# State space layer computed in two halves of the sequence, first loads reordered, check of the MLP weights placed later

## The chip, the cores and the metric

The kernel runs on one core of one Trainium2 chip. The metric is the time of one execution in microseconds (us) as the device gives it; the median of three runs of the kernel before is 909.01 us. The profile is of one further execution.

## The reference

Six layers act on x of 2048 tokens by 128 features, all in float32. `_layernorm` has no weights.

```python
x = L0_attn_x                                        # (1, 2048, 128)
x = x + 0.5 * moe(_layernorm(x))                     # router to 8 experts, top 1, 128x128 each
x = x + ssm(_layernorm(x))                           # below
x = x + 0.5 * moe(_layernorm(x))
x = x + 0.5 * mlp(_layernorm(x))                     # 128 -> 512 -> 512 -> 512 -> 128, ternary weights
x = x + attention(_layernorm(x))                     # 16 heads of 8, causal, rope
x = x + 0.5 * mlp(_layernorm(x))

def ssm(x):
    xn = norm(x) * ln_g + ln_b
    x_proj, z = split(xn @ W_in.T + b_in);  z = silu(z)
    dt = clip(exp(log_dt), 1e-4, 1);  A_bar = exp(-exp(A_log) * dt)        # (128, 16)
    B_proj = x_proj @ W_B.T * dt.mean()                                     # (2048, 16)
    x_mean[t, s] = sum over u <= t of B_proj[u, s] * mean over d of A_bar[d, s] ** (t - u)
    y = (x_mean @ W_C.T + D_skip * x_proj) * z
    return y @ W_out.T + b_out + x
```

## The kernel before

**Tiling.** The 2048 tokens are 16 tiles of 128 (NT), taken in four chunks of 512 (NC = 4, TPC = 4 tiles a chunk). Chunk c goes through the first mixture of experts (stages stats, aggr, apply, turn, logits, bias to gate, then expert, mix and sum for each of its four tiles) and the front of the state space layer (norms outer and inner, affine, proj, zgate, bscale, which writes Bt). A tile of a mixture is two banks of PSUM: for each, one bf16 matmul at L1500 that adds the biases from ebparts and a float32 one at L1501 (two records).

**The long convolution.** It is cut into tiles of 128 tokens: conv_in (L1540) brings each tile's input to the state at its end, with 16 columns, one per tile, for each of the 16 states s; a scan on VectorE (L1321) carries the state over the tiles; conv_out (L1549, L1550) adds the product inside a tile (toep) and what the carried state gives (powers). All of it takes the whole sequence at once: conv_in waits for the last chunk's bscale, conv_out waits for the scan, and every chunk's tail (unmirror, mixc, skip, gated, ssmout) waits for conv_out. Then the second mixture follows, chunk by chunk. Each float32 matmul stands as two records in the trace, so conv_in is 32 and conv_out 64.

**Bias split.** The experts' biases are split into three bf16 parts in ebparts (stage ebias, ScalarE L965 and VectorE L1211, five steps that wait for one another). The first expert matmul waits for all three.

**Weight check.** ScalarE rounds the 5632 columns of the MLP's weights (stage round, L1052, waits for the load of fraw), GpSimd and VectorE compare in eleven pieces (lowpart, L906 and L1340), after which SyncE copies fraw to fw (reload, L817), which the MLP needs; a flag goes to the TensorE stream. This must be over before the first MLP matmul (glu, L1594).

**What sets the order.** `make_plan` asks for stages in an order (`add`, `run`, `wave`: a wave takes one segment of each entry in each turn, and entry n joins at its start turn, LAG = 6 turns apart for the chunks). `settle` then writes every engine's instruction stream: it walks through time with the costs and the predecessors of `stage_jobs`, and gives an engine that is free the job asked for first among those that are ready. Streams are fixed at build time; an engine whose next instruction waits does nothing else. `barrier` ends the head (all before the first MLP), and two more barriers follow. Loads are not known to these costs: before, a load counts as landed at time 0.

**First loads.** SyncE issues x of chunk 0, ident, router_w, expert_wT, x of chunks 1 to 3, the weights of the state space layer and of the attention, and mlp_w, one after the other with no wait. ScalarE's queue issues rows (all 3336 columns, to all partitions), cols and the index tables at the start.

## Time and profile before

| | |
|---|---|
| median of three runs | 909.01 us (905.22 to 909.78) |
| the profiled execution's own time | 909.35 us |
| its span | 907.5 us |
| TensorE matmuls busy | 818.8 us (90%) |
| VectorE busy | 649.9 us (72%) |
| ScalarE busy | 518.8 us (57%) |
| GpSimd busy | 178.1 us (20%) |
| first MLP matmul (L1594) starts | 202.36 us |

The head is what lies before 202.36 us; it is the part whose order is changed. Then come the first MLP, the attention and the second MLP. Times in the rows are microseconds from the span's start.

### The profile page before, as it was taken

Reading aid. Unit: us, or ns where it says so; the run is one execution under the profiler, and the core shown is the slowest. Engines: PE = TensorE matmul, PEld = TensorE weight load, DVE = VectorE, ACT = ScalarE, POOL = GpSimd, SP = SyncE. Lnnn points to the kernel's source line nnn. Section 1 sums busy time; section 2 is a strip of 40 time slices with the busy share of each in tenths; the row PEclk is TensorE's granted clock in tenths of the full one; section 3 lists DMA queues with packets and bytes.
Section 4 is the critical chain, followed back from the end, with each engine's and each line's share of the span. In section 5 each row is a group of like instructions: output and inputs, shape, how many; then the busy total and the mean of one; then the engine's idle time right before and its main releaser. Section 6 shows DMA issues by size and latency. Waiting matters only on the chain.

```text
span 907.5 us, 14144 instructions
## 1 busy us (share of the span) xinstructions
PE 818.8 (90%) x4642; PEld 419.3 (46%) x4642; DVE 649.9 (72%) x1569; ACT 518.8 (57%) x1040; POOL 178.1 (20%) x230
## 2 busy tenths in 40 slices
PE   1598698979979999799999999999999998889998
PEld 1343495536757644334443333333333332247776
DVE  4479827887384689779899988899888881037463
ACT  2463202437656545356665676665667677748675
POOL 3356521573044113102100000000000000003030
PEclk9998559989989989879999999999999999999999
DMA  8001040010003611301300000000000000000000
GB/s 279 36 3 46 0 128 1 1 47 5 1 1 92 157 40 38 90 6 31 85 14 14 1 14 15 1 14 2 14 1 1 1 2 1 1 1 2 25 3 24
DMA packets 17173, 28.17 MB, mean 31 GB/s; under 512 B 3337, under 2 KB 14105, under 8 KB 16409
## 3 DMA queue, kind: packets, MB, share of 16 engines
q1 hardware_dynamic: 15202, 25.11, 9.6%
q10 hardware_dynamic: 864, 1.84, 0.6%
q8 instruction: 49, 0.80, 0.4%
q14 instruction: 34, 0.28, 0.1%
q0 software_dynamic: 1024, 0.13, 0.1%
HBM read 19.85 MB, written 4.21 MB: 27 GB/s over the span
## 4 chain that ended last, share of the span: by engine, by line
PE 80%; DVE 7%; issue 4%; ACT 4%; DMA 2%; SPq 2%; POOL 1%; DVEq 0%; ACTq 0%; POOLq 0%
PE psum L1594 17%; PE psum L1704 15%; PE psum L1687 14%; PE psum L1666 14%; PE psum L1501 5%; ACT prob L1142 2%; PE psum L1650 2%; PE psum L1689 1%; PE psum L1668 1%; DVE xn L1204 1%; DVE mpart L1424 1%; PE psum L1500 1%; PE psum L1483 1%; DMA fraw<-in_mlp_w 1%; DMA qs_early<-mrow 1%
## 5 line engine op out<-in xcount | busy, mean ns | idle before, releaser
L1142 ACT ACTIVATE prob<-psum 128x512 f32<-128x512 f32 (+3 forms) x640 | 301.8, 536 | 167.3 <-PE psum L1687 93.2
L1424 DVE TENSOR_REDUCE mpart<-psum 128x1 f32<-128x512 f32 (+3 forms) x640 | 348.7, 601 | 48.8 <-PE psum L1668 34.9
L1704 PE MATMUL psum<-prob,vaug 128*9 128x512 f32 (+3 forms) x1280 | 152.9, 537 | 0.2 <-DVE cu L1451 0.2
L1594 PE MATMUL psum<-hidH,fw 128*128 128x512 f32 x288 | 118.0, 410 | 4.2 <-issue 3.7
L1594 PE MATMUL psum<-hidL,fw 128*128 128x512 f32 x288 | 115.0, 399 | 0.0
L1400 DVE TENSOR_TENSOR hidL<-fg,hidH 128x512 fp32r<-128x512 f32 x64 | 45.1, 708 | 62.0 <-ACT hidH L1103 62.0
L1687 PE MATMUL psum<-qs_early,ks_early 74*128 74x512 bf16 (+3 forms) x224 | 81.4, 376 | 6.7 <-DMA qs_early<-mrow 6.2
L1666 PE MATMUL psum<-ks_early,qs_early 72*128 72x512 bf16 (+1 forms) x224 | 78.3, 373 | 3.9 <-DVE mpart L1424 1.9
L1666 PE MATMUL psum<-ks_early,qs_late 72*128 72x512 bf16 (+1 forms) x224 | 78.8, 358 | 0.1
L1687 PE MATMUL psum<-qs_late,ks_early 74*128 74x512 bf16 (+3 forms) x224 | 73.7, 358 | 2.3 <-ACT prob L1142 1.9
L1501 PE MATMUL psum<-mw,XT 128*128 128x512 f32 x128 | 69.4, 625 | 0.0
L1594 PEld LDWEIGHTS psum<-hidH,fw 128*128 128x128 f32 x288 | 54.7, 190 | 21.0 <-issue 8.2
L1101 ACT ACTIVATE fg<-psum,cols 128x512 f32<-128x512 f32 x64 | 44.0, 687 | 31.4 <-PE psum L1594 31.4
L1594 PEld LDWEIGHTS psum<-hidL,fw 128*128 128x128 f32 x288 | 54.8, 190 | 13.5 <-issue 1.0
L921 POOL TENSOR_TENSOR hidL<-fg,hidH 128x512 fp32r<-128x512 f32 x24 | 31.2, 1304 | 150.7 <-ACT hidH L1076 150.6
L1668 PE MATMUL psum<-mask_qk,identb 128*128 128x128 bf16 x256 | 56.5, 223 | 0.0
L1689 PE MATMUL psum<-mask_kq,identb 128*128 128x128 bf16 x256 | 55.0, 222 | 0.0
L875 POOL TENSOR_TENSOR rstd<-vareps,neghalf 128x4 f32<-128x4 f32 x28 | 30.3, 1085 | 96.4 <-DVE vareps L1196 96.4
L1451 DVE COPY cu<-psum 128x512 f32<-128x512 f32 x16 | 10.9, 681 | 52.6 <-PE psum L1704 52.6
L1687 PEld LDWEIGHTS psum<-qs_early,ks_early 74*128 74x128 bf16 x224 | 22.3, 100 | 51.9 <-issue 28.7
L1483 PE MATMUL psum<-ident,xn 128*128 128x128 f32 x96 | 17.1, 313 | 30.0 <-DVE xn L1204 26.2
L1704 PEld LDWEIGHTS psum<-prob,vaug 128*9 128x9 f32 x1280 | 21.8, 88 | 48.1 <-issue 26.7
(168 smaller groups left out, 1228.7 us busy)
## 6 DMA issues: line engine op xcount, KB each, us to landing
fraw<-in_mlp_w SPq DMA_DIRECT2D x1, 2816.0 KB, 10.1
fw<-fraw SPq DMA_DIRECT2D x1, 2816.0 KB, 11.8
qs_early<-part_rows SPq DMA_DIRECT2D x24, 96.0 KB
ks_early<-part_rows SPq DMA_DIRECT2D x6, 384.0 KB
qs_late<-part_rows SPq DMA_DIRECT2D x24, 96.0 KB
ks_late<-part_rows SPq DMA_DIRECT2D x6, 384.0 KB
rope<-in_rope SPq DMA_DIRECT2D x8, 256.0 KB, 3.5
rows<-in_rows ACTq DMA_DIRECT2D x1, 1668.0 KB, 7.0
```

The lines of the kernel that those rows point to most:

```text
L921: e.tensor_tensor(hidL[:, 0, c % 2, ob, :], fg[:, gk, :], hidH[:, 0, c % 2, ob, :].bitcast(F32), ALU.subtract).then_inc(sem["keep_low"], 1)
L1101: e.activation(fg[:, gk, :], psum[:, b, :], ACT.Gelu, scale=col(f"h{k}_s", ob)).then_inc(read[b], 1)
L1142: e.activation(prob[:, slot, lo:CH], psum[:, b, lo:CH], ACT.Exp, scale=SCALE).then_inc(read[b], 1)
L1400: e.tensor_tensor(hidL[:, k % 2, c % 2, ob, :], fg[:, gk, :], hidH[:, k % 2, c % 2, ob, :].bitcast(F32), ALU.subtract).then_inc(sem["hid_l ...
L1424: e.tensor_reduce(mpart[:, s % 2, hh, t, k:k + 1], psum[:, b, 0:n], AX.X, ALU.max).then_inc(read[b], 1)
L1501: e.matmul(psum[:, b, :], XT[:, c, tcol(t)], mw[:, CH * h:CH * (h + 1)], start=False, stop=True).then_inc(filled[b], 1)
L1594: m = e.matmul(psum[:, b, :], wt, act, start=i == 0, stop=i == n - 1)
L1666: i = e.matmul(psum[:, b, 0:n], qs[s % QS][0:KR, hh, tcol(t)], ks[k][0:KR, h, 0:n], start=True, stop=k != c)
L1668: i = e.matmul(psum[:, b, n - P:n], identb[:], mask_qk[:], start=False, stop=True)
L1687: i = e.matmul(psum[:, b, lo:CH], ks[k // TPC][:, h, tcol(k % TPC)], qs[s % QS][:, hh, lo:CH], start=True, stop=not diag)
L1689: i = e.matmul(psum[:, b, lo:lo + P], identb[:], mask_kq[:], start=False, stop=True)
L1704: i = e.matmul(psum[32 * hh:32 * hh + DK + 1, b, lo:CH], vaug[:, k, G * g + hh, :], prob[:, slot, lo:CH], start=k == 0, stop=last, skip_gr ...
```

## The change

The sequence is taken in two pieces of two chunks. `conv_in`, `scan` and `conv_out` get a piece number; the product with toep becomes a stage of its own, which does not wait for the scan. Each block has 8 columns for each state where it had 16. U and H get one more column at the front of each state, which carries the first piece's end state into the second (one more copy on VectorE), and U is cleared at the start by GpSimd. The plan asks for chunks 0 and 1 with the parameters, then piece 0's convolution, chunks 2 and 3, the tails and second mixtures of chunks 0 and 1, piece 1's convolution, the tails and second mixtures of chunks 2 and 3, and last the check of the weights. LAG is 10.

SyncE waits for x of chunk 0 before it issues expert_wT and x of chunk 1, for expert_wT before the next loads, and for the state space weights before those of the attention and mlp_w. ScalarE waits for x of chunk 0 before it issues its loads, and rows is loaded in two parts: the 1160 columns of router_b, expert_b and b_out first, those of log_dt and A_log on SyncE behind x. TensorE's first wait no longer includes expert_wT. The plan now counts loads by the times in LANDING, and the costs of some stages, among them those of the attention (max, score, value, evict), are other numbers.

```diff
-LAG = 6
+LAG = 10
+BIAS_N = ROW["log_dt"][0]
+PIECES = 2
+CPP = NC // PIECES
+JP = NT // PIECES
+LANDING = {"x0": 5, "x1": 12, "x2": 16, "x3": 17, "first": 6, "experts": 12, "rows": 11, "params": 18, "cols": 11, "ssm": 20, "mlp": 38}
...
-              "conv_in": lambda: [(PE, 4500, [(SCA, ("decays",))] + [(DVE, ("bscale", c)) for c in chunks])],
-              "scan": lambda: [(SCA, 500, [(PE, ("conv_in",))], 0, [("conv_in", 0)]), (DVE, 700, [(SCA, key), (GPS, ("skew",))])],
-              "conv_out": lambda: [(PE, 8500, [(DVE, ("scan",)), (SPQ, ("skew",))] + powers), (SCA, 500, [(PE, key)], 0, [key + (0,)])],
-              "round": lambda: [(SCA, 4900, [])],
+    if stage in ("conv_in", "toeplitz", "scan", "conv_out"):
+        p, = a
+        landed = [(DVE, ("bscale", c)) for c in range(CPP * p, CPP * (p + 1))]
+        return {"conv_in": lambda: [(PE, 3500, [(SCA, ("decays",)), *landed])],
+                "toeplitz": lambda: [(PE, 3500, [(SPQ, ("skew",)), *landed])],
+                "scan": lambda: [(SCA, 450, [(PE, ("conv_in", p))], 0, [("conv_in", p, 0)]),
+                                 (DVE, 900, [(SCA, key), (GPS, ("skew",))] + ([(DVE, ("scan", p - 1))] if p else []))],
+                "conv_out": lambda: [(PE, 3500, [(PE, ("toeplitz", p)), (DVE, ("scan", p))]), (SCA, 450, [(PE, key)], 0, [("toeplitz", p, 0)])]}[stage]()
+              "round": lambda: [(SCA, 4900, [("in", "mlp")])],
...
-        return [(PE, 30 + 0.43 * n + (70 if k == s // NG else 0), [(SPQ, ("loadq", s)), (SPQ, ("loadk", k)), *behind]),
-                (DVE, 1.05 * n + 110, [(PE, key)] + ([(DVE, ("tops", s - 2))] if s >= 2 else []), 0, [key + (0,)])]
+        return [(PE, 4 + 0.42 * n + (59 if k == s // NG else 0), [(SPQ, ("loadq", s)), (SPQ, ("loadk", k)), *behind]),
+                (DVE, 1.04 * n + 147, [(PE, key)] + ([(DVE, ("tops", s - 2))] if s >= 2 else []), 0, [key + (0,)])]
...
+def conv_steps(p):
+    return [("conv_in", (p,), (ANY,)), ("toeplitz", (p,), (ANY,)), ("scan", (p,), ()), ("conv_out", (p,), ())]
...
-    plan.wave([(LAG * c, moe_steps(0, c) + front_steps(c)) for c in range(NC)] + [(1, split_steps()), (2 * LAG, param_steps())])
-    plan.wave([(0, [[("conv_in", (), (ANY,))], [("scan", (), ())], [("conv_out", (), (ANY,))]]), (0, check_steps())])
     mlp = {c: iter(mlp_steps(0, c, ANY)) for c in range(NC)}
-    plan.wave([(LAG * c, tail_steps(c) + moe_steps(1, c) + ([next(mlp[c]) for _ in range(MLP_IN - 1)] if c < 2 else [])) for c in range(NC)])
+    first = [moe_steps(0, c) + front_steps(c) for c in range(NC)]
+    later = [tail_steps(c) + moe_steps(1, c) + ([next(mlp[c]) for _ in range(MLP_IN - 1)] if c < 2 else []) for c in range(NC)]
+    plan.wave([(1, split_steps())] + [(LAG * c, first[c]) for c in range(CPP)] + [(2 * LAG, param_steps())])
+    for p in range(PIECES):
+        plan.run(conv_steps(p))
+        plan.wave([(LAG * n, segments) for n, segments in enumerate(first[CPP * (p + 1):CPP * (p + 2)])])
+        plan.wave([(n, segments) for n, segments in enumerate(later[CPP * p:CPP * (p + 1)])])
+    plan.wave([(0, check_steps())])
...
-            e.dma_start(mw[:], dram["expert_wT"]).then_inc(sem["ld_first"], 16)
-            for c in range(1, NC):
+            e.wait_ge(sem["x_in0"], 16)
+            e.dma_start(mw[:], dram["expert_wT"]).then_inc(sem["ld_experts"], 16)
+            e.dma_start(X[:, tile_rows(1), :], xin[:, tile_rows(1), :]).then_inc(sem["x_in1"], 16)
+            e.wait_ge(sem["ld_experts"], 16)
+            for c in range(2, NC):
                 e.dma_start(X[:, tile_rows(c), :], xin[:, tile_rows(c), :]).then_inc(sem[f"x_in{c}"], 16)
+            e.dma_start(rows[:, BIAS_N:NROW], dram["rows"][:, BIAS_N:NROW].broadcast_to((P, NROW - BIAS_N))).then_inc(sem["ld_params"], 16)
...
+            e.wait_ge(sem["ld_ssm"], 80)
             e.dma_start(wide[:], dram["wide"].rearrange("k p d -> p k d")).then_inc(sem["ld_att"], 16)
...
-            e.dma_start(rows[:], dram["rows"].broadcast_to((P, NROW))).then_inc(sem["ld_rows"], 16)
+            e.wait_ge(sem["x_in0"], 16)
+            e.dma_start(rows[:, 0:BIAS_N], dram["rows"][:, 0:BIAS_N].broadcast_to((P, BIAS_N))).then_inc(sem["ld_rows"], 16)
...
+                if p:
+                    e.wait_ge(sem["scan"], p)
+                    e.tensor_copy(U[:, p, :, 0:1], H[:, p - 1, :, JP:JP + 1]).then_inc(sem["state"], 1)
+                    e.wait_ge(sem["state"], p)
+                e.tensor_tensor_scan(H[:, p, :, :].rearrange("p s j -> p (s j)"), carry[:].rearrange("p s j -> p (s j)"),
+                                     U[:, p, :, :].rearrange("p s j -> p (s j)"), 0.0, ALU.mult, ALU.add).then_inc(sem["scan"], 1)
...
-                    i = e.matmul(psum[:, b, NT * s:NT * (s + 1)], decay[:, s, :], Bt[:, s, :], start=True, stop=True)
+                    i = e.matmul(psum[:, b, JP * s:JP * (s + 1)], decay[:, s, :], Bt[:, s, JP * p:JP * (p + 1)], start=True, stop=True)
...
+            def toeplitz(p):
+                for s in range(S):
+                    e.matmul(psum[:, b, JP * s:JP * (s + 1)], toep[:, s, :], Bt[:, s, JP * p:JP * (p + 1)], start=s == 0, stop=False, skip_group_check=True)
...
+            def conv_out(p):
+                for s in range(S):
+                    i = e.matmul(psum[:, b, JP * s:JP * (s + 1)], powers[:, s, 0:P], H[:, p, s, 0:JP], start=False, stop=s == S - 1, skip_group_check=True)
```

## Rows read from the trace of the kernel before

**Rows 1.** The page in 40 slices of 22.7 us: busy tenths, granted clock.

```profile
PE   1598698979979999799999999999999998889998
...
PEclk9998559989989989879999999999999999999999
```

**Rows 2.** Stretches: length, PE, PEld, DVE, ACT, POOL busy, clock, DMA, GB/s.

```profile
32.60:42.00 9.40, 9.33 (x20) 4.97 (x21) 5.80 (x19) 2.09 (x7) 4.43 (x6) 1.00 0.00 1
42.00:81.00 39.00, 37.59 (x124) 16.94 (x122) 32.09 (x144) 23.77 (x70) 23.34 (x45) 1.00 0.09 28
81.00:114.00 33.00, 21.94 (x61) 12.45 (x60) 30.11 (x97) 7.80 (x13) 19.82 (x23) 0.57 0.00 0
114.00:137.00 23.00, 20.79 (x96) 20.63 (x96) 4.24 (x8) 0.93 (x2) 3.99 (x4) 0.50 0.44 126
137.00:154.00 17.00, 15.26 (x90) 10.13 (x91) 11.32 (x39) 3.23 (x7) 2.08 (x2) 0.90 0.00 1
154.00:195.40 41.40, 39.69 (x145) 20.33 (x143) 36.00 (x163) 16.39 (x51) 22.90 (x46) 1.00 0.00 1
195.40:202.40 7.00, 1.10 (x9) 0.90 (x9) 4.78 (x21) 1.97 (x5) 5.75 (x9) 0.72 0.27 93
...
400.00:740.00 340.00, 338.79 (x2339) 129.18 (x2338) 308.58 (x611) 224.26 (x469) 19.71 (x28) 1.00 0.05 14
```

**Rows 3.** The timeline, bias split to first expert matmul: start, length, instruction, wait.

```profile
7.78 1.16 ACT L965 ACTIVATE ebparts<-rows 128x1152 bf16<-128x1152 f32 x1 [2.42 <-DMA rows<-in_rows]
...
13.02 1.35 DVE L1211 TENSOR_TENSOR rows<-rows,ebparts 64x1152 f32<-64x1152 f32 x1
...
14.41 1.16 ACT L965 ACTIVATE ebparts<-rows 64x1152 bf16<-64x1152 f32 x1 [3.46 <-DVE rows L1211]
...
17.22 1.35 DVE L1211 TENSOR_TENSOR rows<-rows,ebparts 32x1152 f32<-32x1152 f32 x1
...
26.53 4.90 ACT L1052 ACTIVATE fw<-fraw 128x5632 fp32r<-128x5632 f32 x1 [8.26 <-DMA fraw<-in_mlp_w]
31.45 1.16 ACT L965 ACTIVATE ebparts<-rows 32x1152 bf16<-32x1152 f32 x1
...
32.67 0.61 PE L1500 MATMUL psum<-ebparts,partsel 128*128 128x512 bf16 x1 [9.39 <-ACT ebparts L965]
```

**Rows 4.** Loads: KB each, us to landing; the wait for x.

```profile
rows<-in_rows ACTq DMA_DIRECT2D x1, 1668.0 KB, 7.0
...
rope<-in_rope SPq DMA_DIRECT2D x8, 256.0 KB, 3.5
...
fw<-fraw SPq DMA_DIRECT2D x1, 2816.0 KB, 11.8
...
11.50 0.87 DVE L1187 BATCH_NORM_STATS2 stats<-X 128x6 f32<-128x128 f32 x4 [11.50 <-DMA X<-in_x]
```

**Rows 5.** The timeline of TensorE, expert matmuls early and later.

```profile
34.77 0.63 PE L1500 MATMUL psum<-ebparts,partsel 128*128 128x512 bf16 x1
...
72.44 0.38 PE L1500 MATMUL psum<-ebparts,partsel 128*128 128x512 bf16 x1
...
73.51 0.38 PE L1500 MATMUL psum<-ebparts,partsel 128*128 128x512 bf16 x1
```

**Rows 6.** The timeline: matmuls with few columns, and the copy of the weights.

```profile
80.71 1.04 PE L1518 MATMUL psum<-wbT,XP 128*128 128x16 f32 x8 [1.41 <-ACT XP L997]
...
111.71 1.73 PE L1518 MATMUL psum<-wbT,XP 128*128 128x16 f32 x8
...
114.28 6.98 PE L1540 MATMUL psum<-Bt,decay 128*128 128x16 f32 x32 [0.83 <-DVE Bt L1287]
...
118.36 0.59 SPq L817 DMA_DIRECT2D fw<-fraw  x1
```

**Rows 7.** Groups by line and shape, 400 to 800 us, attention.

```profile
L1424 DVE TENSOR_REDUCE mpart<-psum 128x1 f32<-128x512 f32 x397 | 253.2, 681 | 16.1 <-PE psum L1666 9.3 <-PE psum L1668 5.2
L1142 ACT ACTIVATE prob<-psum 128x512 f32<-128x512 f32 x421 | 222.4, 601 | 92.0 <-PE psum L1687 76.0 <-PE psum L1689 11.8 <-PE psum L1704 3.3
```

More of the change, by code:

```diff
@@ L218, in stage_jobs @@
         if stage == "stats":
-            before = {"moe1": [], "outer": [(GPS, ("sum", 0, c, t)) for t in range(TPC)], "inner": [(DVE, ("apply", "outer", c))],
+            before = {"moe1": [("in", f"x{c}")], "outer": [(GPS, ("sum", 0, c, t)) for t in range(TPC)], "inner": [(DVE, ("apply", "outer", c))],
                       "moe2": [(DVE, ("ssmout", c))], "mlp1": [(GPS, ("sum", 1, c, t)) for t in range(TPC)],
@@ L231, in stage_jobs @@
             free = [(PE, ("down", *user))] if user else []
-        return [(PE, 650, [(DVE, ("apply", which, c)), *free])]
+        return [(PE, 550, [(DVE, ("apply", which, c)), ("in", "first"), *free])]
     if stage in ("logits", "bias", "top", "shift", "rank", "best", "pick", "gate"):
@@ L246, in stage_jobs @@
         before = plan.half_before[a]
-        return [(PE, 2200, [(SCA, ("logits", layer, c))] + [(SCA, ("ebias", r)) for r in range(EBIAS)]),
+        return [(PE, 2180, [(SCA, ("logits", layer, c)), ("in", "experts")] + [(SCA, ("ebias", r)) for r in range(EBIAS)]),
                 (SCA, 1200, [(PE, key), (DVE, ("gate", layer, c))] + ([(GPS, ("sum", *before))] if before else [])),
@@ L267, in stage_jobs @@
     powers = [(SCA, ("powers", n)) for n in range(S // 2)]
-    chunks = range(NC)
     if stage == "ebias":
         r, = a
-        return [(SCA, 1300, [(DVE, ("ebias", r - 1))] if r else [])] + ([(DVE, 1400, [(SCA, key)])] if r + 1 < EBIAS else [])
+        return [(SCA, 1200, [(DVE, ("ebias", r - 1))] if r else [("in", "rows")])] + ([(DVE, 1400, [(SCA, key)])] if r + 1 < EBIAS else [])
     if stage == "powers":
@@ L385, in late_jobs @@
         free = [(PE, ("value", *plan.tiles[tile - PR // G]))] if tile >= PR // G else [("phase", 1)]
-        return [(PE, 30 + 0.43 * n + (70 if k >= TPC * c else 0), [(GPS, ("rows", s)), *behind] + [(SPQ, ("ones", q)) for q in range(c + 1)]),
-                (SCA, 0.83 * n + 110, [(PE, key)] + free, 0, [key + (0,)])]
+        return [(PE, 4 + 0.42 * n + (59 if k >= TPC * c else 0), [(GPS, ("rows", s)), *behind] + [(SPQ, ("ones", q)) for q in range(c + 1)]),
+                (SCA, 0.845 * n + 169, [(PE, key)] + free, 0, [key + (0,)])]
     if stage == "value":
@@ L392, in late_jobs @@
         after = [(DVE, ("evict", s - 1))] if s and not k else []
-        return [(PE, 60 + 1.95 * n, [(SCA, ("score", s, k, hh)) for hh in range(G)] + [(SCA, ("val", k // TPC)), *behind, *after])]
+        return [(PE, 55 + 1.86 * n, [(SCA, ("score", s, k, hh)) for hh in range(G)] + [(SCA, ("val", k // TPC)), *behind, *after])]
     if stage == "evict":
         s, = a
-        return [(DVE, 650, [("phase", 1), (PE, ("value", s, TPC * (s // NG + 1) - 1))] + ([(PE, ("finish", s - 1))] if s else []))]
+        return [(DVE, 690, [("phase", 1), (PE, ("value", s, TPC * (s // NG + 1) - 1))] + ([(PE, ("finish", s - 1))] if s else []))]
     if stage == "finish":
@@ L1532, in krow_in, with conv_in @@
                 e.matmul(psum[0:1, b, :], meanw[:, 0:1], powers[:, 4 * q:4 * q + 4, 1:P + 1], start=True, stop=True).then_inc(filled[b], 1)
-            def conv_in():
-                (b, f), (bt, ft) = place["conv_in", 0], place["zgate", NC - 1, 0]
+            def conv_in(p):
+                b, f = place["conv_in", p, 0]
                 e.wait_ge(read[b], f)
                 e.wait_ge(sem["decays"], 1)
-                e.wait_ge(read[bt], ft + 1)
+                for c in range(CPP * p, CPP * (p + 1)):
+                    bt, ft = place["zgate", c, 0]
+                    e.wait_ge(read[bt], ft + 1)
@@ L1546, in conv_out @@
                 e.wait_ge(sem["k_in"], 16)
-                e.wait_ge(sem["scan"], 1)
+                for c in range(CPP * p, CPP * (p + 1)):
+                    bt, ft = place["zgate", c, 0]
+                    e.wait_ge(read[bt], ft + 1)
                 for s in range(S):
-                    e.matmul(psum[:, b, NT * s:NT * (s + 1)], toep[:, s, :], Bt[:, s, :], start=True, stop=False)
-                    i = e.matmul(psum[:, b, NT * s + 1:NT * (s + 1)], powers[:, s, 0:P], H[:, NT * s:NT * (s + 1) - 1], start=False, stop=True)
+                    e.matmul(psum[:, b, JP * s:JP * (s + 1)], toep[:, s, :], Bt[:, s, JP * p:JP * (p + 1)], start=s == 0, stop=False, skip_group_check=True)
```

56 lines of the change are left out of this document (30 added, 26 removed).

## The prediction

> **What bounds the kernel now.** I read the page first: TensorE is near 9 tenths in most slices, with a hole at the start and a granted clock of 5 tenths in the fifth and sixth slice [rows 1]. From 400 to 740 us TensorE is busy 338.8 of 340 us [rows 2]: another order of the same attention work has nothing to gain there. So the change is decided in the head, and that I read by stretch, then in the timeline at the seams.
>
> The head has five parts [rows 2, 3].
> - To 32.67 us TensorE waits for the third split of the biases. ScalarE's stream holds the rounding of the MLP weights ahead of that split, and the rounding waits until 26.53 us for its 2816 KB load. VectorE had handed over the split's input at 17.22 + 1.35 = 18.57 us.
> - 32.6 to 81 us: TensorE 46.9 of 48.4 us busy, with the first mixture.
> - 81 to 114 us: VectorE 30.1 of 33 us busy with the fronts, TensorE 21.9, its granted clock 0.57, mostly the 1.2 GHz level.
> - 114 to 154 us: the convolution and the first tails. VectorE works 4.2 of the first 23 us. The clock is 0.50 (1.2 GHz) to 137 us, then 0.90.
> - 154 to 195.4 us: the second mixture, TensorE 39.7 of 41.4 us at 2.4 GHz. Then 7.0 us go from the last turn through the barrier to the first MLP matmul at 202.4.
>
> VectorE and TensorE are thus each full in their own stretches and idle in the other's.
>
> **The start.** Before, x of chunk 0 was there at 11.50 us, behind rows and much else; rows (1668 KB) took 7.0 us [rows 4]. Now SyncE issues x alone at the same place, with only 68 KB beside it. The nearest row is a 256 KB load in 3.5 us [rows 4]: 0.8 + 3.5 = 4.3 us. Then the short part of rows (580 KB) starts beside expert_wT and x of chunk 1, together with the index tables about 1.5 MB. Bounds for its landing are 3.5 us (as the 256 KB load) and 7.0 us (as the whole of rows); I take 6.0, since other loads run beside it: 10.4 us. The split follows: ScalarE 1.16, VectorE 1.35, 1.16, 1.35, 1.16 us [rows 3], 6.2 in sum, with four hand-overs of some 0.1: 17.0. VectorE has stats and apply of chunks 0 and 1 between, as it had before (its second step waited there): + 0.8. First expert matmul at **17.8 us**, 14.9 earlier. Bounds: 14.5 us (landing after 3.5, nothing between), and 19.8 us, when the old chain only loses the rounding (18.57 + 1.16 + 0.1). What is late next is expert_wT, issued at about 5 us: even with the 7.0 us of the longer load it is there at 12.
>
> For the x load, the Trainium skill (DMA: Bandwidth & Descriptors, "Anatomy of one DMA — SWDGE (gpsimd) path") gives a fixed 2.0 us plus bytes over 436 GB/s; by it, as an estimate, x would be there after 2.6 us and the start 0.9 us earlier than my sum. The row of 3.5 us is this chip's own, on the queue in question, and holds other loads beside it, so I keep it.
>
> The waits added on SyncE hold back x of chunks 2 and 3 (needed only after two mixtures' norms), parameters, state space weights and mlp_w. Nothing of these is asked for before some 20 us, and the rounding is placed from 38 us on. These cost nothing on the path. ScalarE's loads stand behind its wait for x, and so does everything else in its stream; its first work needs rows anyway.
>
> **TensorE's work after the start.** Because the rest of the head becomes a pool from which both engines can be fed, I sum work at 2.4 GHz. From [rows 2], each stretch's busy time by its clock: 9.3 at the slow pace, as a pair of matmuls recurs after 2.10 us at 32.67 and 34.77 against 1.07 at 72.44 and 73.51 [rows 3, 5], though the clock column reads 1.00 there: 4.7. Then 37.6; 21.9 x 0.57 = 12.5; 20.8 x 0.50 = 10.4; 15.3 x 0.90 = 13.7; 39.7. Sum 118.6.
> - Added matmuls: 96 records become 192 (six blocks of 32 where there were three). The eight-column form is not in the trace. A block of 32 with 16 columns took 6.98 us at 0.50, and its weight loads are as many, so I take no gain from fewer columns. Eight such matmuls took 1.73 us at 0.50 and 1.04 at full clock [rows 6]; a block at full clock is therefore 6.98 / 1.66 = 4.2 by the ratio and 3.5 by halving. I take 3.8: three more blocks, + 11.4 (bounds 10.5 and 12.6; nothing if columns counted, and + 20.9 if they run at 0.50).
> - The first 9.4 us run at the slow pace again: + 4.7.
> - One turn with logits of chunk 1 was done before 32.6 us and now lies behind the start: + 1.6.
> Together **136.3 us**.
>
> VectorE: the stretches give 124.3 us from 32.6 to 202.4 and some 10 of what stood ahead of it; the second scan, the copy and the longer rows add about 1 (a scan of the old size was under 1 us). Against TensorE's 136 it is no longer the bound, if both are fed at once.
>
> **How full can TensorE be?** Where work abounded it was 96% busy (37.6 of 39, 39.7 of 41.4). The new order has the second mixtures of chunks 0 and 1 (a fourth of the head's expert work) to lay beside the fronts of 2 and 3, where TensorE had 11 idle us and the low clock. Against full use: a chunk's chain of norms, with GpSimd between, is serial; ScalarE's rounding, 4.9 us, now falls among experts that need it for eviction; after piece 1's convolution the tails and norms of chunks 2 and 3 have little beside them, some 8 us; and the streams are fixed by estimated costs. I take 90%: 136.3 / 0.90 = 151.4 us, last expert matmul at 17.8 + 151.4 = 169.2 us, where it was 195.4. The 7.0 us to the MLP stay. Difference **- 26.2 us**.
>
> **The rest.** The check of the weights is asked for last. Before, the copy to fw was issued at 118.36 and took 11.8 us, long hidden. Now it must be issued by about 176.2 - 12.4 = 163.8 us. The eleven comparisons are 0.7 us each on VectorE and fit its gaps, so no cost, but the cover is thinner. The attention's costs in the plan are nearer the rows (1.04 x 512 + 147 = 679 against 681 measured, 0.845 x 512 + 169 = 602 against 601 [rows 7]); TensorE is full there, so 0, with 3 us either way.
>
> Against the profiled execution's own 909.35 us: 909.35 - 26.2 = 883.2. The median of the runs is 0.3 lower. I predict **883 us**.
>
> **Rivals.**
> 1. Only the start is won: the two engines stay out of step, the doubled matmuls and in-order streams eat the overlap. For it: two serial tail phases where there was one. Against: VectorE's 19 idle us at 114 to 137. 909.35 - 14.9 = 894 (892 to 904 with TensorE at 85 to 79%).
> 2. TensorE is fed nearly without a break, 96 to 100%: 17.8 + 142.0 or 136.3, so 874 to 868. For it: VectorE's total is smaller. Against: the end of the head, where only chunks 2 and 3 remain.
> 3. The copy of the weights becomes the last wait: if the last comparison falls at the head's end, 169.2, the copy lands at 169.2 + 12.4 = 181.6 instead of a start at 176.2: 5.4 late, 889. For it: lowest place in the order. Against: before, pieces were also done in a VectorE that was 9 tenths full.
> 4. Slower than before: the clock. With gaps of a few us while VectorE led (81 to 114 us) TensorE fell to 1.2 GHz, and stayed there through 23 us that were 90% busy. The new order spreads such serial chains over the head and has twice the small matmuls, 6.98 us a block at that level. A stretch of L us on TensorE's path at 1.2 GHz leaves L/2 of work undone; beyond L = 52 the 26.2 us are gone, and at L = 80 the time is 883 + 40 = 923. For it: before, 56 us were at the low level. Against: there is far more filler. The Trainium skill (TensorE: Matmul & The Clock Gate, "HAM oscillation — how this bites in real kernels") says that idle gaps put the clock back to half; by it, as in [rows 2] after 81 us, each of the new valleys could start such a stretch.
> 5. The greedy order comes out no better at all than before and gives the start back in stalls: 909.
>
> **How the numbers follow.** Forecast (85 to 95%, 875 to 892): 0.45. Rival 1: 0.22. Rival 2: 0.17. Rival 3: 0.08. Rival 4: 0.05. Rival 5: 0.03. The forecast's own range reaches into 1 and 2 for 8 in 10: 868 (100%) to 902 (80%: 17.8 + 170.4 = 188.2, 7.2 earlier). What is left out is rivals 4 and 5 and the outer parts of 1 and 2. A measurement can tell about 0.5%, 4.5 us, from no change: faster than 904.5 in 0.92, the same 0.03, slower than 913.5 in 0.05.
>
> **What would show it.** The start: the first L1500-like matmul at 15 to 20 us, with no rounding between the splits. The convolution: six blocks of 32, each under 4.2 us, at a granted clock near 1; 7 us each would be rival 4. The pool: VectorE above 8 tenths with no slice near 0 between 20 and 165 us. The end of the head: first MLP matmul near 176 us, waiting for the barrier and not for fw. After it, the same length as before, 705 us from first MLP matmul to the end of the span, within 3. I am wrong in the main if the head ends before 165 or after 188 us, or if what follows it moves by more than 5.

## The result, and the profile after

The changed kernel takes 945.42 us in the median (941.04 to 950.96), the kernel before, on the same chip, 909.39. The ratio is 1.040, 95% interval 1.036 to 1.045: **slower by 36 us, where 26 us faster was predicted**, and outside the range of 868 to 902. The profiled execution spans 941.2 us (907.5 before) at a mean granted clock of 0.922 (0.947). In two of the kernels below, e8 and e12, three and four of the ten runs lay more than 1.5% above the fastest one, at lower clocks; the medians of the others are 905.5 and 905.8 us.

The page, in 40 slices of 23.5 us (as [rows 1]):

```profile
PE   1889899779979899599999999999999999879998
...
PEclk9997777689989989689996999999899999989999
```

TensorE is busy from the second slice on, as planned. What [rows 1] doesn't have are the sixes and sevens in the clock of the first third, and further on a six in the 22nd slice and an eight in the 29th, where it had nines.

The start (as [rows 3]; start, length, instruction, wait):

```profile
9.57 0.17 DVE L1384 TENSOR_SCALAR glu_s<-cols 128x4 f32<-128x4 f32 x1 [9.57 <-DMA cols<-in_cols]
...
9.91 0.86 DVE L1214 BATCH_NORM_STATS2 stats<-X 128x6 f32<-128x128 f32 x4
...
14.99 0.60 ACT L995 ACTIVATE XT<-psum 128x512 f32<-128x512 f32 x1 [6.83 <-PE psum L1515]
15.48 1.15 ACT L990 ACTIVATE ebparts<-rows 128x1152 bf16<-128x1152 f32 x1
...
18.06 1.16 ACT L990 ACTIVATE ebparts<-rows 64x1152 bf16<-64x1152 f32 x1 [1.23 <-DVE rows L1238]
...
20.84 1.16 ACT L990 ACTIVATE ebparts<-rows 32x1152 bf16<-32x1152 f32 x1 [1.36 <-DVE rows L1238]
...
22.09 0.59 PE L1533 MATMUL psum<-ebparts,partsel 128*128 128x512 bf16 x1 [4.51 <-issue]
```

The rounding is gone from between the splits. But the first split starts at 15.48 us behind the eviction of chunk 0's transpose, that waits for the norm, and the norm stands on VectorE behind `glu_s`, the scale factors of the MLP, which wait for the load of cols until 9.57 us. x was there at 3.7.

The head by stretch (as [rows 2]: length; PE, PEld, DVE, ACT, POOL busy; clock, DMA, GB/s):

```profile
22.00:60.00 38.00, 34.70 (x107) 15.69 (x108) 30.07 (x125) 25.71 (x56) 19.27 (x34) 0.96 0.21 79
60.00:80.00 20.00, 16.91 (x92) 11.05 (x90) 17.03 (x64) 7.97 (x24) 13.10 (x20) 1.00 0.17 53
80.00:97.00 17.00, 17.00 (x70) 14.77 (x70) 9.83 (x36) 1.03 (x3) 6.70 (x9) 0.50 0.00 0
97.00:110.00 13.00, 11.46 (x55) 6.10 (x53) 9.13 (x32) 4.89 (x10) 5.68 (x9) 1.00 0.00 1
110.00:136.00 26.00, 22.36 (x92) 16.97 (x93) 17.18 (x63) 4.68 (x10) 8.94 (x9) 0.61 0.05 14
136.00:153.00 17.00, 17.00 (x65) 8.91 (x63) 7.64 (x31) 4.01 (x13) 2.02 (x5) 1.00 0.51 149
153.00:182.00 29.00, 23.61 (x109) 18.81 (x109) 19.45 (x81) 5.64 (x15) 12.43 (x24) 0.60 0.00 1
182.00:203.00 21.00, 20.12 (x58) 9.26 (x58) 12.62 (x53) 8.18 (x25) 9.90 (x22) 0.91 0.00 1
```

From 22.1 to 203 us TensorE is busy 163.2 of 180.9 us, 90%. Each stretch's busy time by its clock gives 133.3 us of work at full clock; the other 29.8 busy us are what the low clock cost (8.5 at 80 to 97, 8.7 at 110 to 136, 9.4 at 153 to 182). In [rows 2] the same sum from 32.6 to 195.4 us is 21.4. VectorE, above 8 tenths to 165 us by the prediction, is below 8 tenths in seven of the eight.

The convolution's blocks (as the block of [rows 6]):

```profile
76.27 3.63 PE L1575 MATMUL psum<-Bt,decay 128*128 128x8 f32 x32
79.76 6.73 PE L1586 MATMUL psum<-Bt,toep 128*128 128x8 f32 x32
86.34 6.97 PE L1592 MATMUL psum<-H,powers 128*128 128x8 f32 x32
...
122.66 5.23 PE L1575 MATMUL psum<-Bt,decay 128*128 128x8 f32 x32
...
150.48 3.63 PE L1586 MATMUL psum<-Bt,toep 128*128 128x8 f32 x32
153.97 5.92 PE L1592 MATMUL psum<-H,powers 128*128 128x8 f32 x32
```

A block takes 3.5 us at full clock (76.27 to 79.76) and 7.0 at half, and the clock falls inside the second, with TensorE 100% busy. Only two of the six blocks are under the 4.2 us that the prediction gave. The second piece's last two blocks run only at 150 to 160 us, behind the second mixtures of chunks 0 and 1.

Other falls of the clock follow waits of TensorE for VectorE:

```profile
112.00 0.27 PE L1614 MATMUL psum<-ebparts,partsel 128*128 128x128 bf16 x1 [3.54 <-DVE YT L1364]
...
176.90 1.08 PE L1515 MATMUL psum<-ident,xn 128*128 128x128 f32 x4 [3.77 <-DVE xn L1231]
```

Read in steps of 3 us, some 21 us of what the low clock cost lie in the blocks and just behind them (78 to 99, 123 to 135 and 153 to 171 us), and some 10 behind waits (45 to 51, 111 to 122 and 174 to 186 us).

The first MLP matmul comes at 207.38 us (202.36 before), 5.0 later. The first one of the second MLP comes at 844.62 (811.09); between them lie the first MLP and the attention, together 28.5 us longer. The attention's first product comes 102.6 us after the first MLP matmul (102.2 before), so the loss is in the attention. The rest is alike (96.6 and 96.4 us). The stretch between the two MLPs' first matmuls, first of the kernel before, then of the changed one:

```profile
202.36:811.09 608.73, 580.07 (x3713) 261.12 (x3713) 457.46 (x940) 383.98 (x774) 69.50 (x76) 0.97 0.09 25
```

```profile
207.38:844.62 637.24, 599.82 (x3712) 265.98 (x3713) 460.68 (x940) 380.29 (x774) 68.80 (x76) 0.94 0.09 24
```

The instructions are the same. TensorE stands 37.4 us in place of 28.7, + 8.8; the other + 19.8 are busy time, nearly all of it from a lower clock: 580.07 x 0.97 = 563 and 599.82 x 0.94 = 564 us at full clock. The time is lost where TensorE runs out of rows of maxima (changed kernel, TensorE's timeline, then the stretches):

```profile
382.59 0.39 PE L1708 MATMUL psum<-ks_early,qs_early 72*128 72x512 bf16 x1 [0.72 <-DVE mpart L1456]
...
395.70 0.61 PE L1729 MATMUL psum<-qs_early,ks_early 74*128 74x512 bf16 x1 [8.59 <-DMA qs_early<-mrow]
```

```profile
384.00:396.00 12.00, 3.22 (x10) 0.82 (x11) 4.18 (x9) 0.00 (x0) 1.05 (x2) 0.50 0.49 97
396.00:402.00 6.00, 6.00 (x20) 2.63 (x19) 3.80 (x7) 4.26 (x8) 0.00 (x0) 0.50 0.00 0
...
504.00:512.00 8.00, 7.69 (x22) 3.06 (x23) 4.57 (x9) 4.56 (x8) 0.00 (x0) 0.50 0.05 20
512.00:520.00 8.00, 8.00 (x29) 2.29 (x31) 6.43 (x13) 1.57 (x3) 0.00 (x0) 0.50 0.00 0
```

The kernel before has the first gap too, with 5.49 us of waiting up to 385.52 where the changed one has 8.59. The second, at 501 to 504 us, is new, and 16 us at half clock follow it; a shorter stretch at half clock is at 664 to 670 us. The maxima themselves show why: VectorE's instructions of the maxima's line alone in 100 us of the attention, kernel before and changed (length, busy, count):

```profile
402.40:502.40 100.00, 81.38 (x151) 1.00 0.12 33
```

```profile
407.40:507.40 100.00, 74.38 (x137) 0.98 0.13 33
...
707.40:845.00 137.60, 60.95 (x106) 0.99 0.00 1
```

151 maxima in 100 us became 137, though each takes what it took; 106 are left for the last part, where before there were 68 after 702.4. VectorE isn't slower; it is given fewer. TensorE's stream shows the order itself: its products for maxima and then its products for scores in the same 100 us, kernel before and changed:

```profile
402.40:502.40 100.00, 48.65 (x151) 1.00 0.12 33
402.40:502.40 100.00, 41.22 (x129) 1.00 0.12 33
```

```profile
407.40:507.40 100.00, 43.33 (x138) 0.98 0.13 33
407.40:507.40 100.00, 37.35 (x122) 0.98 0.13 33
```

The maxima gain a lead of 22 on the scores before, and of 16 in the changed kernel, where at 504 us the row of maxima for the next scores comes 1.35 us too late.

### The profile page after: what moved, and what is told of

The parts are those of the page before. It is cut to its first block, busy times and chain, and to the rows that moved or that the text cites. A ratio compares the mean times of both kernels' runs of the same rounds, so it can differ in the third digit from the quotient of the medians.

```text
span 941.2 us, 14383 instructions
## 1 busy us (share of the span) xinstructions
PE 855.7 (91%) x4738; PEld 439.4 (47%) x4738; DVE 651.7 (69%) x1571; ACT 515.2 (55%) x1042; POOL 176.2 (19%) x231
## 4 chain that ended last, share of the span: by engine, by line
PE 77%; DVE 8%; issue 6%; ACT 4%; DMA 2%; POOL 2%; DVEq 0%; ACTq 0%; POOLq 0%
PE psum L1636 17%; PE psum L1746 15%; PE psum L1708 13%; PE psum L1729 13%; PE psum L1534 4%; ACT prob L1169 2%; DVE mpart L1456 2%; PE psum L1692 2%; PE psum L1731 1%; PE psum L1710 1%; DMA qs_early<-mrow 1%; DVE xn L1231 1%; PE psum L1515 1%; PE psum L1533 1%; DVE stats L1214 1%
## 5 line engine op out<-in xcount | busy, mean ns | idle before, releaser
L1169 ACT ACTIVATE prob<-psum 128x512 f32<-128x512 f32 (+3 forms) x640 | 297.7, 536 | 199.2 <-PE psum L1729 108.4
L1746 PE MATMUL psum<-prob,vaug 128*9 128x512 f32 (+3 forms) x1280 | 158.2, 546 | 0.2 <-DVE cu L1483 0.2
L1729 PE MATMUL psum<-qs_early,ks_early 74*128 74x512 bf16 (+3 forms) x224 | 79.5, 391 | 11.5 <-DMA qs_early<-mrow 9.9
L1708 PE MATMUL psum<-ks_early,qs_early 72*128 72x512 bf16 (+1 forms) x224 | 83.1, 397 | 6.0 <-DVE mpart L1456 3.9
L1708 PE MATMUL psum<-ks_early,qs_late 72*128 72x512 bf16 (+1 forms) x224 | 76.1, 359 | 0.3 <-DVE mpart L1456 0.3
L1729 PE MATMUL psum<-qs_late,ks_early 74*128 74x512 bf16 (+3 forms) x224 | 70.2, 359 | 4.0 <-ACT prob L1169 3.1
L1534 PE MATMUL psum<-mw,XT 128*128 128x512 f32 x128 | 71.4, 642 | 0.0
L1708 PEld LDWEIGHTS psum<-ks_early,qs_early 72*128 72x128 bf16 x224 | 22.0, 104 | 59.2 <-issue 37.0
L967 POOL DMA_DIRECT2D qs_early<-mrow x16 | 8.7, 545 | 212.8 <-DVE mrow L1475 212.8
L1729 PEld LDWEIGHTS psum<-qs_early,ks_early 74*128 74x128 bf16 x224 | 22.8, 104 | 43.8 <-ACT prob L1169 12.1
## 6 DMA issues: line engine op xcount, KB each, us to landing
fw<-fraw SPq DMA_DIRECT2D x1, 2816.0 KB, 12.1
```

The costliest lines, as they stand in the source:

```text
L1169: e.activation(prob[:, slot, lo:CH], psum[:, b, lo:CH], ACT.Exp, scale=SCALE).then_inc(read[b], 1)
L1534: e.matmul(psum[:, b, :], XT[:, c, tcol(t)], mw[:, CH * h:CH * (h + 1)], start=False, stop=True).then_inc(filled[b], 1)
L1708: i = e.matmul(psum[:, b, 0:n], qs[s % QS][0:KR, hh, tcol(t)], ks[k][0:KR, h, 0:n], start=True, stop=k != c)
L1729: i = e.matmul(psum[:, b, lo:CH], ks[k // TPC][:, h, tcol(k % TPC)], qs[s % QS][:, hh, lo:CH], start=True, stop=not diag)
L1746: i = e.matmul(psum[32 * hh:32 * hh + DK + 1, b, lo:CH], vaug[:, k, G * g + hh, :], prob[:, slot, lo:CH], start=k == 0, stop=last, skip_gr ...
```

## Experiments

Medians are of 4 to 10 runs each beside the kernel before on the same chip (909.3, 909.4, 911.0 and 911.5 us in the four groups of runs). e6 and e16, which don't compute the layer, ran once each.

**Which half of the change costs?** All of the attention's planned costs put back in the changed kernel, and put forward in the kernel before:

```
-(DVE, 1.04 * n + 147 ... (SCA, 0.845 * n + 169 ... (PE, 4 + 0.42 * n ... 55 + 1.86 * n ... (DVE, 690
+(DVE, 1.05 * n + 110 ... (SCA, 0.83 * n + 110 ... (PE, 30 + 0.43 * n ... 60 + 1.95 * n ... (DVE, 650
```

> The changed kernel with the planner's costs of the attention stages (max, score, value, evict) as they were before; nothing else differs. The changed kernel lost 28.7 us behind the first MLP matmul (733.8 us against 705.1) and 5.0 us ahead of it. Theory A, the new costs write a worse order of the attention: some 705 us behind the head, total 914 to 920 us. Rival B, the later part is slower because the head leaves the banks, the clock or the buffers in another state: total 940 to 948 us, the later part stays near 734.

> The kernel before with nothing changed but the planner's costs of max, score, value and evict, as in the change. Theory A: 932 to 942 us, the attention loses 22 to 29 us. Rival B: 905 to 914 us, no difference.

Measured: 919.9 us (ratio 1.010, 1.007 to 1.014) and 937.7 us (1.030, 1.025 to 1.035). The six planned numbers cost 25.5 us in one kernel and 28.3 in the other, everything else in the change some 10. That is more than the 5.0 us at the first MLP matmul above. The six kernels below whose head is planned as in the change (e1, e5, e9, e10, e13, e14) put that matmul at 206.3 to 211.7 us, the changed kernel at 207.4: one profile tells the head's length only within some 5 us.

**Which number?** The kernel with old costs, and in it ScalarE's, VectorE's, or TensorE's costs alone new.

> The changed kernel with the attention's old planned costs, except one: a score's eviction on ScalarE keeps the new 0.845 n + 169 ns (602 at 512 columns, the old cost is 535). Back to back, these evictions follow each other every 0.54 to 0.545 us in the trace of before, while one of them is recorded as 0.60 long. With all old costs the kernel took 919.9 us, with all new ones 945.4. Theory A1 (the plan holds ScalarE to be slower than it is, issues scores too late and the maxima too seldom; ScalarE has 640 of these evictions and is the nearest engine to TensorE in the attention): most of the 25 us come back with this one number, 935 to 945 us. Theory A2 (it is VectorE's cost of a maximum, or TensorE's, or no single one): 917 to 925 us.

> The changed kernel with the attention's old planned costs, except one: a score's maximum on VectorE keeps the new 1.04 n + 147 ns (679 at 512 columns, the old cost is 648; back to back they follow each other every 0.60 us). All old: 919.9 us; all new: 945.4; ScalarE's eviction alone new: 917.7. Theory A3 (the damage comes from VectorE's cost: its stream holds the maxima, whose lag behind the scores is what TensorE waited for in the changed kernel): 935 to 945 us. Theory A4 (it comes from TensorE's lower costs, or only from all together): 916 to 923 us.

> The changed kernel with the attention's old planned costs, except TensorE's three: 4 + 0.42 n for a score or a maximum's product (219 at 512 columns in place of 250, its surcharge for the mask 59 in place of 70) and 55 + 1.86 n for a value product (1007 in place of 1058). Theory A4 (the plan holds TensorE to be faster than it is beside what surrounds a product, so it puts scores and maxima where TensorE is not yet there, and the rows of maxima asked for ahead run out): 935 to 945 us. Theory A3 (VectorE's cost): 916 to 923 us. If neither this nor the run with VectorE's cost moves, the damage needs them together.

Measured: 917.7, 929.0 and 940.5 us (1.010, 1.019 and 1.033; each within 0.004). ScalarE's is innocent, against A1. VectorE's costs 9 us and TensorE's 20.6, so each engine has a part: A4's range is met by TensorE's costs, but 929.0 lies outside both theories' ranges for VectorE's. TensorE's new 219 ns for a score is nearer to its pace (0.22 us from one to the next), and does the most harm. What lines the kernels up is the planned TensorE work of a score over that of its maximum, where a score's work is two products and a fourth of a value product: 764/648 = 1.18 old, 1.125, 1.065, and 690/679 = 1.016 all new.

**Is it the ratio?** All costs new but VectorE's at 600 ns (690/600 = 1.15); all costs old but VectorE's at 752 (764/752 = 1.016):

```
-(DVE, 1.04 * n + 147    (e13)        -(DVE, 1.05 * n + 110    (e14)
+(DVE, 1.04 * n + 68                  +(DVE, 1.05 * n + 214
```

> The changed kernel as it is, all new costs, but a maximum on VectorE planned at 1.04 n + 68 ns, 600 at 512 columns: what it takes back to back in the trace, where 679 is what one alone takes. Planned TensorE work over VectorE work per score: 690/600 = 1.15. Theory R (the ratio decides: where the plan holds VectorE to be nearly as loaded as TensorE, it lets TensorE wait for maxima that on the chip come earlier, and orders the streams by waits that aren't there): 918 to 929 us, like the kernels of 1.18 (919.9) and 1.125 (929.0). Theory A4 (TensorE's new costs are themselves what hurts): 938 to 946 us.

> The changed kernel with the attention's old costs, but a maximum on VectorE planned at 1.05 n + 214 ns, 752 at 512 columns, so that the ratio is 764/752 = 1.016 as with all new costs, with TensorE's costs old. Theory R: 942 to 950 us, as the changed kernel (945.4). Theory A4: no worse than with VectorE's new cost alone, 925 to 933 us.

Measured: 920.3 us (1.011, 1.007 to 1.014) and 954.8 us (1.048, 1.045 to 1.052). One number of the changed kernel, put back to what VectorE takes back to back, returns all 25 us. And VectorE's number raised until the ratio is the change's, with TensorE's costs old, makes it worse than the change did. TensorE in the middle of the attention, e13 and then e14, beside 338.79 at 1.00 in [rows 2]:

```profile
400.00:740.00 340.00, 338.74 (x2334) 129.66 (x2336) 309.10 (x612) 222.10 (x465) 19.78 (x28) 0.99 0.05 14
```

```profile
400.00:740.00 340.00, 329.34 (x2097) 122.52 (x2098) 283.48 (x559) 195.23 (x415) 18.63 (x26) 0.94 0.05 14
```

e14 went beyond the 942 to 950 that the ratio gave: with the same ratio its VectorE is planned 11% slower still. So the ratio puts the kernels in order, and isn't the whole law; A4's 925 to 933 is out.

**The head: the loads alone, and the second piece's place.** e3 is the kernel before with the new loads, their landings in the plan and the late rounding. e4 is e1 with this:

```
 for p in range(PIECES):
     plan.run(conv_steps(p))
     plan.wave(... first[CPP * (p + 1):CPP * (p + 2)] ...)
-    plan.wave([(n, segments) for n, segments in enumerate(later[CPP * p:CPP * (p + 1)])])
+plan.wave([(n, segments) for n, segments in enumerate(later)])
```

> The kernel before with the loads of the change alone: order and waits of the loads, rows in two parts, load times in the plan, the rounding ready only when mlp_w is there. One convolution over the whole sequence, LAG 6, the old attention costs. Theory A of the start, the 10.6 us won at the first expert matmul (22.1 against 32.7) reach the end: 896 to 901 us. Rival B, the VectorE-bound fronts and the convolution take it back: 905 to 913 us.

> As the first of these runs, but the second piece's convolution is asked for ahead of the tails and second mixtures of chunks 0 and 1. In the changed kernel its last block ran at 154 to 160 us though its input was there 20 us before, and the tails of chunks 2 and 3 then stood alone. Theory A, this place in the order costs the head: first MLP matmul at 190 to 198 us instead of 207, total 8 to 16 us below the first run. Rival B, the head is held back by TensorE's low clock in the blocks and around them: within 4 us of the first run.

Measured: 908.0 us (0.999, 0.995 to 1.002) and 909.9 us (0.999, 0.996 to 1.002). The loads move the first expert matmul from 32.7 to 22.7 us, and the first MLP matmul stays at 203.0 (202.4): 10 us won at the start are given back. From the first expert matmul to 197 us, read in steps of 2 us, TensorE waits 24.3 us (18.2 in the kernel before, to 195.4) and loses 28.0 to the low clock (21.4). The second piece's early place brings 10 us over e1; the first MLP matmul, at 202.4 us, is later than the 190 to 198 that the expectation gave.

**The start, and one piece or two.** e7 is e4 with one dependency in the plan; e8 is e1 with one piece; e12 is e8 with that dependency:

```
-"scales": lambda: [(DVE, 500, [])]            (e7, e12)       -PIECES = 2     (e8, e12)
+"scales": lambda: [(DVE, 500, [("in", "cols")])]              +PIECES = 1
```

> The changed kernel with the old attention costs and the second piece of the convolution asked for ahead of the tails of chunks 0 and 1 (909.9 us), and besides that the plan is told that the scale factors of the MLP wait for the load of cols (it held them ready at time 0, so they stood first in VectorE's stream and held up the norm of chunk 0 until 9.57 us, and with it the first eviction on ScalarE, behind which the first split of the biases stood at 15.48). Both theories: the norm's statistics start at about 3.7 us and the first expert matmul comes at 17 to 18 us, as predicted for the change, instead of 22. Theory C1 (the head is worth what its start is worth): 5 us less, 905. Theory C2 (what TensorE gains at the start it loses again at the low clock before the barrier, as the kernel with the new loads alone did): 908 to 911, first MLP matmul within 1.5 us of 202.4.

> The changed kernel with the attention's old costs and the convolution in one piece (PIECES = 1): loads, order of asking and starting lags stay as changed, the tails of all chunks are asked for after the one convolution. In two pieces it took 919.9. Theory D1 (the second piece, asked for behind the second mixtures of chunks 0 and 1, and its three added blocks cost the 10 us): 908 to 912 us. Theory D2 (two pieces are worth their overlap, and the loss lies elsewhere in the new order, such as the tails started with a lag of one turn in place of six): 918 us or more.

> The kernel of 909.4 us (changed, old attention costs, convolution in one piece) with the scale factors waiting for cols in the plan. Theory D3 (two pieces bring nothing; only the loads and this wait do): 903 to 907 us, within 2 us of the 905.5 us of the version in two pieces with its second piece asked for early. Theory D4 (two pieces bring the overlap once the start is right): 908 to 910 us, 3 us or more behind it.

Measured: 905.5 us (0.994, 0.992 to 0.997), 909.4 (0.998, 0.995 to 1.001) and 907.9 (0.996, 0.992 to 1.000), the last two being medians of all ten runs. In e7 the chain is the one the prediction summed (e7's timeline):

```profile
3.77 0.87 DVE L1214 BATCH_NORM_STATS2 stats<-X 128x6 f32<-128x128 f32 x4 [3.77 <-DMA X<-in_x]
...
9.36 1.15 ACT L990 ACTIVATE ebparts<-rows 128x1152 bf16<-128x1152 f32 x1
...
15.75 1.16 ACT L990 ACTIVATE ebparts<-rows 32x1152 bf16<-32x1152 f32 x1 [1.36 <-DVE rows L1238]
...
17.01 0.59 PE L1533 MATMUL psum<-ebparts,partsel 128*128 128x512 bf16 x1 [5.55 <-ACT ebparts L990]
```

First expert matmul at 17.0 us, first MLP matmul at 197.6, 4.9 earlier than in e4: C1 holds, the start is worth what it is. One piece, asked for in this order, is 10.5 us or more faster than two as in the change (D1 against D2), and as fast as two with the second piece early: 905.8 us for e12 beside 905.5 for e7, which is D3's number. The profiles say why (TensorE's part of the head, e7 and then e12):

```profile
17.00:190.50 173.50, 161.57 (x630) 102.86 (x630) 116.61 (x458) 61.31 (x154) 74.47 (x124) 0.82 0.14 43
```

```profile
17.00:185.50 168.50, 138.18 (x528) 81.31 (x534) 117.56 (x463) 61.71 (x154) 75.72 (x125) 0.86 0.14 45
```

Two pieces do bring the overlap: TensorE waits 11.9 us in place of 30.3. But they pay for it with 11.7 us of added work, the three blocks, and with 29.6 us lost to the low clock in place of 17.9 (in steps of 2 us). The cost is above the gain. The 5 us between these two profiles aren't in the medians; e12's is its fastest run.

**The clock by itself.**

> Not the layer: TensorE alone, the output is a copy of x. 48 wide f32 matmuls (512 columns), then 6 blocks of 32 with 8 columns, 32 wide, 6 blocks of 32 with 16 columns, 32 wide, six times (a block of 8 columns, 4 wide), 32 wide, six times (a block of 8 columns, 8 wide), 32 wide, one block of 8 columns, 32 wide; no instruction waits for another engine. Theory B1 (blocks of few columns bring the granted clock down although TensorE never pauses): 1.00 in the wide stretches, 0.50 from within the first block rows on, a block going from 3.5 to 6.8 us, and the first wide ones after it still slow. Theory B2 (the clock falls only where TensorE waits; in the head it had gaps ahead of the blocks): the granted clock is 1.00 throughout after the first microseconds and every block takes 3.5 us.

> Not the layer: TensorE alone, the output is a copy of x. 32 wide f32 products between four stretches: sixteen times (4 of 8 columns, 4 wide); sixteen times (4 of 8, 2 wide); eight times (16 of 8, 8 wide); sixteen times (8 of 8, 2 wide). Theory B1 (short runs of few-column products with wide ones between keep the clock): granted clock 1.00 in the first stretch and over 0.9 in the second, and about 0.6 to 0.7 in the third, whose share of narrow work is the first one's times two in runs four times as long. Theory B3 (the share of narrow work in a stretch decides, whatever the length of its runs): the second and third alike, the fourth the lowest, near 0.5.

TensorE alone never waits, and yet (e6; length; PE and PEld busy, DVE, POOL; clock):

```profile
30.00:50.00 20.00, 20.00 (x48) 8.83 (x47) 0.00 (x0) 0.00 (x0) 1.00 0.00 1
...
52.00:54.00 2.00, 2.00 (x21) 2.00 (x20) 0.00 (x0) 0.00 (x0) 1.00 0.00 0
...
56.00:58.00 2.00, 2.00 (x11) 2.00 (x11) 0.00 (x0) 0.00 (x0) 0.50 0.00 0
...
62.00:90.00 28.00, 28.00 (x133) 28.00 (x133) 0.00 (x0) 0.00 (x0) 0.50 0.00 1
...
131.50:133.50 2.00, 2.00 (x6) 0.82 (x5) 0.00 (x0) 0.00 (x0) 1.00 0.00 0
...
165.00:234.00 69.00, 69.00 (x325) 69.00 (x324) 0.00 (x0) 0.00 (x0) 0.50 0.00 0
```

Wide products ran at 1.00; from 50.5 us the engine ran products of 8 columns, and by 56 us it was at 0.50 and stayed there for 70 us of them. With wide ones it came back. 16 columns did the same (165 to 234). e16, first stretch (runs of 0.95 us), third (3.6 us) and fourth (1.85 us, with the largest share of narrow work, half of the time):

```profile
50.00:80.00 30.00, 30.00 (x113) 16.85 (x112) 0.00 (x0) 0.00 (x0) 1.00 0.00 1
...
270.00:300.00 30.00, 30.00 (x99) 17.41 (x99) 0.00 (x0) 0.00 (x0) 0.77 0.00 1
...
330.00:360.00 30.00, 30.00 (x170) 21.50 (x168) 0.00 (x0) 0.00 (x0) 1.00 0.00 1
```

B1 holds in its direction and B3 falls: the fourth stretch, forecast lowest by B3, kept 1.00, and so did the second. Only the third stretch, with runs of 3.6 us and narrow products in a third of the time (0.77 above, 0.89 over the whole stretch from 205 to 290 us, where 0.6 to 0.7 was expected), dips, again and again to 0.50.

**Blocks cut in parts, in the layer.** e11 is e7 with every block in four parts, 0.3 us or more apart; e15 is e11 with VectorE's cost at 598.

```
+if q:
+    return [(PE, 3500 // SUBS, [(PE, ("part", name, p, q - 1))], 300)]
```

> The kernel of 905.5 us (changed, old attention costs, second piece asked for early, scale factors waiting for cols in the plan), with each convolution block of 16 states cut in four parts of 4 states that the plan may lay apart by 0.3 us or more, so that wide expert matmuls come between. Theory B1 (runs of few-column matmuls bring the clock down, as with TensorE alone, and short ones with wide work between do so less): granted clock over 0.8 in the convolution's first blocks instead of 0.5, first MLP matmul 4 to 8 us earlier, 898 to 902 us. Against it: with TensorE alone, blocks of 64 records alternating with 16 wide records still ran at 0.6. Theory B3 (the share of narrow work in the whole stretch decides and not the length of one run of it; and the plan pays 5 us for the breaks): clock as before, 906 to 912 us.

> The kernel of 901.1 us (changed, old attention costs, second piece early, scale factors waiting for cols, blocks in four parts), with a maximum on VectorE planned at 1.05 n + 60 ns, 598 at 512 columns, its back-to-back time: ratio 764/598 = 1.28. TensorE was already busy 338.7 of 340 us in the attention's middle. Theory R, with TensorE full the ratio has nothing more to give: 899 to 903 us. If its direction goes on beyond 1.18: 896 to 898. If VectorE then comes late in the steps where it carries other work: 904 to 912.

Measured: 901.1 us (0.990, 0.986 to 0.993) and 902.3 us (0.990, 0.986 to 0.995). Both beat the kernel before by about 1%, and are the fastest here. But not by the clock (e11):

```profile
118.19 1.72 PE L1587 MATMUL psum<-Bt,decay 128*128 128x8 f32 x8
119.75 1.85 PE L1598 MATMUL psum<-Bt,toep 128*128 128x8 f32 x8
121.46 1.85 PE L1587 MATMUL psum<-Bt,decay 128*128 128x8 f32 x8
```

The plan laid parts of two blocks alternately, so the run of narrow products wasn't cut, and the clock at 120 to 140 us is 0.50 as in e7. B1 wasn't tested by it: the median lies in B1's range, the clock doesn't, and the first MLP matmul comes 1.4 us earlier than in e7 where 4 to 8 were expected. That e11 is better than e7 (0.990 against 0.994, intervals that overlap) isn't shown. e15: with TensorE full, more planned slack brings nothing.

## Why the prediction was wrong

**The attention's costs: "TensorE is full there, so 0, with 3 us either way". This step failed, and made + 25 to + 28 us.** It compared the new numbers with the mean length of one instruction in [rows 7], 681 and 601 ns, and called them nearer. But one instruction's recorded length isn't its share of the engine. The same rows say so: VectorE's group has 397 instructions and 253.2 busy us, 638 ns each, and ScalarE's 421 and 222.4, 528 each. These are near the old costs of 648 and 535. The lengths overlap from one instruction to the next. Of the fixed overhead of such an instruction, the Trainium skill (Perfetto Trace Analysis, "Optimizing Scalar/DVE Operations") says that the profiled latency is about twice the time the engine is busy with it, since the half with the write acknowledgement runs beside the next instruction. The two rows agree that there is an overlap, of 43 and 73 ns of the recorded 681 and 601.

That covers VectorE's number, worth 9 us alone (e9). TensorE's new numbers are nearer to its pace and cost 20.6 us alone (e10): the old costs held both engines to be slower than they are, in a ratio that gave a good order. And a full TensorE was taken as proof that its order has no price. A full engine shows that this order is good, not that every order is. With VectorE planned as nearly the bound, the stream has 137 maxima in the time of 151 and a smaller lead of maxima on scores; the rows of maxima run out, TensorE stands 9 us longer, and the clock that falls in the gaps takes twice as much again. The last link, from the ratio to the order, isn't shown: it was read from the kernels' times and counts, not followed inside the planner.

**The start: 17.8 us, measured 22.1.** x landed at 3.7 (4.3 summed), the rows of the biases some 9.2 (3.70 + 5.5; 10.4 summed), and from the first split to the first expert matmul it took 6.6 us (7.4 summed). Two queues were missed: the scale factors ahead of VectorE's first norm, with no load in their dependencies, and chunk 0's transpose ahead of the first split on ScalarE. With the first out of the way (e7) the start is 17.0.

**TensorE's work: 136.3 us, measured 133.3**, and blocks of 3.5 us at full clock (3.8 taken, 3.5 the lower bound, no gain from fewer columns): right. Most of the 3 us are the slow pace at the start: it lasted 4.2 us here, from 22.09 us on, where the 9.4 of before were counted. **Busy 90% of the time, measured 90%**: right too. **But 136.3 / 0.90 = 151.4 left out the clock.** The work was counted at 2.4 GHz and the 10% were all idle time, so the forecast gave back the 21.4 us that [rows 2] lost to the clock, and the change lost 29.8. This step failed too. In the kernel before, TensorE was already busy for 144.6 of the 162.8 us of these stretches, 89%. So the 11.3 us that the forecast gained after the start were 21.4 us of low clock and 3 of waiting, less 13 of added work. It is rival 4, held at 0.05, with its price about as written (60 us at the low level, half of it lost) and its cause too narrow: it had gaps and serial chains bring the clock down. They do (384 to 396 us above, and some 10 us of the head's loss), but two thirds of the head's loss lie in and behind the blocks of narrow products, and there the clock fell with TensorE full. The sum closes: 22.1 + 133.3 + 29.8 + 17.7 idle = 202.9, the end of the last stretch (the last expert matmul ends at 201.4), where 17.8 + 151.4 = 169.2 was forecast; 4.3 of the difference are the start, 29.8 the clock. The idle time was sized right, at 17.7 us (15.1 in the forecast). From the end of that stretch to the first MLP matmul it took 4.5 us, where 7.0 were taken. With the 28.5 us of the attention this makes the 59.8 us between 883.2 and the 943.0 of the profiled execution.

The Trainium skill (TensorE: Matmul & The Clock Gate, "HAM oscillation — how this bites in real kernels"), cited for rival 4, speaks of waits between groups of products. e6 shows a fall with no wait at all, and there the measurement decides.

**The rest.** The check of the weights at the end cost nothing: the copy to fw was issued at 134.21 us and took 12.1, so it landed at 146, long before the first MLP matmul, and rival 3 falls. "After it the same length within 3 us" was the sign that the attention was untouched; it moved by 28.7, and the text had called more than 5 its refutation.

## What to carry to other kernels

Feed a planner the time from one instruction's start to the next one's in a back-to-back stretch (600 ns for a maximum, which gave 920.3 us in e13), never the mean recorded length of one (679, 945.4 us), and change the costs of engines that feed each other together, since the order follows their ratio. A group's busy time over its count is nearer than the mean length, but 638 ns would make the ratio 690/638 = 1.08, between the kernels of 940 and 929 us; that wasn't run. That an engine is full in a trace says nothing of what another order would do to it. A forecast that fills a stretch with TensorE's work must say at which clock it runs, and the price of few-column products must be summed at the low clock when they stand in blocks. Alone on TensorE, short runs between wide products kept the clock (e16); no run shows yet that this pays in the layer. When a plan is told when loads land, every stage that reads one needs the dependency, or it is put first and waits for it.

## What the runs showed of the hardware

In e6, with TensorE never idle, the granted clock was 0.50 through 70 us of f32 products of 8 or 16 columns and 1.00 in the wide ones around them, but for the first few us after the narrow ones; in e16, runs of 0.95 and 1.85 us between wide products kept 1.00. Each is one execution. Eight or sixteen columns made no difference: 384 records took 77.2 us with 8 and 77.5 with 16.
